# Second expert layer as three bf16 products for the first 31 blocks, with the last batch's attention tail placed ahead of the blocks and the last norms reordered

**Profile.** How to read it: one execution, slowest core, us unless ns; L and a number is a source line. 1 busy time by engine, 2 the same in 40 slices (tenths; PEclk the granted TensorE clock), 3 DMA queues, 4 the chain that set the end, 5 groups by cost and what they waited for, 6 DMA issues and landing times.

```text
span 317.9 us, 8016 instructions
## 1 busy us (share of the span) xinstructions
PE 262.3 (83%) x2500; PEld 191.0 (60%) x2538; DVE 215.7 (68%) x700; ACT 163.0 (51%) x357; POOL 144.0 (45%) x195
## 2 busy tenths in 40 slices
PE   7939999999999998889768759799999999998000
PEld 3803566656565755545434348789898989897000
DVE  4868888988888888699977524372268222898480
ACT  4603666676767666547435634235545445455401
POOL 9391322222022402007377802347788744667641
PEclk9975999999999999999999959799999999999655
DMA  6660019073494959912011121113322324602221
GB/s 215 166 168 36 0 36 236 2 202 64 122 227 86 194 93 200 189 33 70 20 42 52 43 70 44 33 38 92 86 61 68 88 67 139 197 28 68 81 69 33
DMA packets 38371, 29.88 MB, mean 94 GB/s; under 512 B 2998, under 2 KB 33718, under 8 KB 38332
## 3 DMA queue, kind: packets, MB, share of 16 engines
q1 hardware_dynamic: 35836, 24.22, 34.3%
q0 software_dynamic: 2496, 5.15, 4.8%
HBM read 12.42 MB, written 14.85 MB: 86 GB/s over the span
## 4 chain that ended last, share of the span: by engine, by line
PE 59%; DVE 19%; issue 7%; POOL 5%; ACT 3%; DMA 3%; another core or an unknown queue 1%; SPq 0%; POOLq 0%; ACTq 0%; DVEq 0%
PE pO L1435 13%; DVE nm L808 7%; PE pO L1237 6%; PE pS L1224 6%; PE pR L1205 5%; PE pS L1418 4%; PE pS L1420 3%; PE pS L1419 3%; POOL xg L544 2%; PE pS L1413 2%; DVE qT L798 2%; PE pS L1179 2%; PE pS L1185 2%; PE pS L1181 2%; PE pS L1180 2%
## 5 line engine op out<-in xcount | busy, mean ns | idle before, releaser
L698 ACT ACTIVATE e_ring<-pS 128x512 f32<-128x512 f32 x128 | 74.5, 600 | 60.0 <-PE pS L1224 59.5
L808 DVE TENSOR_REDUCE nm<-pR 128x2 f32<-128x512 f32 x128 | 84.0, 685 | 13.3 <-remote 11.0
L554 POOL DMA_INDIRECT yg<-y_sb,y_to x46 | 45.7, 993 | 43.3 <-DVE y_to L1036 24.9
L1435 PE MATMUL pO<-w_f,e_ring 128*128 x368 | 52.3, 286 | 0.0
L1224 PE MATMUL pS<-qT,kD 128*128 128x256 bf16 x256 | 49.4, 277 | 2.0 <-ACT e_ring L698 1.3
L1205 PE MATMUL pR<-kD,qT 128*128 128x512 bf16 x106 | 43.1, 408 | 7.4 <-DMA kD<-kT 4.3
L544 POOL DMA_INDIRECT xg<-x1w,posu x32 | 32.4, 1014 | 30.8 <-issue 24.6
L1435 PEld LDWEIGHTS pO<-w_f,e_ring 128*128 128x128 f32 x368 | 45.2, 194 | 0.5
L1030 DVE TENSOR_TENSOR xs_lo<-pS,xs_hi 128x128 bf16<-128x128 f32 x46 | 13.1, 285 | 47.8 <-ACT xs_hi L733 47.7
L749 ACT ACTIVATE e_ring<-pS 128x512 f32<-128x512 f32 x46 | 27.4, 597 | 29.6 <-PE pS L1420 28.5
L1418 PE MATMUL pS<-xs_hi,w_hi 128*128 128x128 bf16 x184 | 35.6, 226 | 2.5 <-DVE xs_lo L1030 1.0
(11 more groups left out here) (220 smaller groups left out, 502.4 us busy)
## 6 DMA issues: line engine op xcount, KB each, us to landing
xg<-blank SPq DMA_DIRECT2D x7, 780.0 KB, 10.1
x_row<-xg SPq DMA_DIRECT2D x46, 65.0 KB
kD<-kT SPq DMA_DIRECT2D x32, 64.0 KB, 2.1
wst<-w SPq DMA_DIRECT2D x2, 1024.0 KB, 6.2
kD<-yg SPq DMA_DIRECT2D x3, 512.0 KB, 5.6
xg<-blank SPq DMA_DIRECT2D x1, 1105.0 KB, 17.0
xg<-blank SPq DMA_DIRECT2D x1, 1040.0 KB, 12.7
xT_f<-xT SPq DMA_DIRECT2D x4, 256.0 KB, 11.2
```

Source lines behind the costliest of these rows:

```text
L554: nc.gpsimd.indirect_dma_start(out=yg[k], out_offset=bass.IndirectOffsetOnAxis(ap=y_to[:, b:b + 1], axis=0), in_=y_sb[:, b % Y_RING, :], i ...
L698: nc.scalar.activation(e_ring[:, h // 2 % 4, h % 2].rearrange("p c t -> p (c t)"), pS[:, h % 2, :], ACT.Exp, scale=SCALE).then_inc(exp_don ...
L808: V.tensor_reduce(nm[:, tc, h:h + 2], pR[:, u % 2, :].rearrange("p (h t) -> p h t", t=T), AX_X, ALU.max, negate=True).then_inc(max_done, 1)
L1435: last = mm(bank, g_f[:, b % G_RING, m * P:(m + 1) * P], w2_f[:, bass.ds(e, 1), m, :].rearrange("p a d -> p (a d)"), start=False, stop=(m ...
```

**Starting point.**

| what | value |
|---|---|
| time, median of 3 runs | 319.11 us (317.98 to 319.71) |
| the profiled execution: time, span | 320.11 us, 317.9 us |
| busy: TensorE, VectorE, ScalarE, GpSimd | 262.3, 215.7, 163.0, 144.0 us |
| 190 to 200 us: TensorE busy, VectorE busy, granted clock | 8.44 us, 3.88 us, 0.94 |
| 200 to 210 us: the same | 9.15 us, 5.30 us, 0.83 |
| 250 to 260 us: the same | 9.95 us, 2.89 us, 1.00 |
| 230 to 240 us: GpSimd busy | 8.79 us |
| TensorE's idle time ahead of the first block's transposing at 185.08 us | 3.48 us, ended by the load of the rows (x_row) |
| second layer (L1435) of the first and the last block starts | 191.7 us, 292.82 us |
| eviction of the last block (y_sb) starts, takes | 293.81 us, 0.29 us |
| write of the last block (yg) runs, in the chain | 297.44 us, for 2.32 us |

**Task.**

```python
# x: 8 batches x 256 tokens x 128 features, float32
x = _layernorm(x + attention(x))              # 16 heads of depth 8, with rotation
logits = x @ Wg + bg
top2_vals, top2_idx = top_k(logits, 2)        # 2 of 8 experts for each token
scores = softmax(top2_vals)
h = gelu(x @ W1[e] + b1[e])                   # 128 -> 512, exact gelu
y = h @ W2[e] + b2[e]                         # 512 -> 128
out = layer_norm(x + sum_over_2(scores * y), gamma, beta)
return _layernorm(x + out)
```

**Modification.** In the first 31 blocks the gelu's output is split by VectorE into a bf16 high and low half (`split_hidden`), and the second layer is twelve bf16 products instead of four float32 ones, one block later in TensorE's order (`finished`). w2 is split likewise on GpSimd (`split_second`) between the halves of attention steps 3 and 4; the other 15 blocks keep float32. The last batch's attention tail (`TAIL_FIRST`) runs ahead of the first block instead of between the blocks. GpSimd makes three of the last norms' deviations after the last block's write instead of among the last blocks, and the last four tiles' output is normalised by VectorE instead of ScalarE. A few pieces in the order lists of attention steps 6 and 7 (`SIXTH`, `LAST_VECTOR`) change places; that part of the diff is cut.

```diff
--- before.py
+++ after.py
@@ -45,6 +45,7 @@
 SPARE = 2 + SBLK[0] * P
 X_RING, S_RING, G_RING, Y_RING = 6, 3, 4, 8
 BROWS = 34
+H_RING = 3
 
 
 EARLY = {}
@@ -140,6 +141,8 @@
         w1_hi = sb("w1_hi", [P, NE, HID], BF16)
         w1_lo = sb("w1_lo", [P, NE, HID], BF16)
         w2_f = sb("w2_f", [P, NE, NM, D])
+        w2_hi = sb("w2_hi", [P, NE, NM, D], BF16)
+        w2_lo = sb("w2_lo", [P, NE, NM, D], BF16)
         lg = sb("lg", [P, NT, NE])
         mx = sb("mx", [P, NT, NE])
         ix = sb("ix", [P, NT, NE], U32)
@@ -167,6 +170,8 @@
         emap = sb("emap", [1, SPANS, MAPW], I32)
         e_of = sb("e_of", [P, SPANS, MAPW])
         umap = sb("umap", [1, SPANS, MAPW], I32)
+        g_hi = qT[:].rearrange("p a g t -> p (a g t)")[:, 0:H_RING * HID].rearrange("p (n h) -> p n h", h=HID)
+        g_lo = kT[:].rearrange("p a g t -> p (a g t)")[:, 0:H_RING * HID].rearrange("p (n h) -> p n h", h=HID)
         g_f = e_ring[:].rearrange("p a h c t -> p (a h) (c t)")
         y_sb = sb("y_sb", [P, Y_RING, D])
         y_got = kD[:].rearrange("p a g j t -> p (a g j t)").bitcast(F32).rearrange("p (n k d) -> p n k d", k=2, d=D)
@@ -236,6 +241,7 @@
         minus_done = sem("minus_done")
         mv2_done, rs2_done = [sem(f"mv2_done{k}") for k in range(2)], [sem(f"rs2_done{k}") for k in range(2)]
         scaled_done, y_sum_done, x1b_done, fin_done = sem("scaled_done"), sem("y_sum_done"), sem("x1b_done"), sem("fin_done")
+        g_split = sem("g_split")
         warm, bh_qk_done = sem("warm"), sem("bh_qk_done")
         out_done = [sem(f"out_done{i}") for i in range(NC + 1)]
 
@@ -256,17 +262,18 @@
...
-        TAIL = [["oT0", "oT1"], ["attT"], ["fc"], ["x3"], ["gate3"], ["rank3", "cnt1"], ["pref1"]]
+        LAST_VECTOR = ["m12", "rank2", "oT0", "m13", "cnt0", "m14", "oT1", "m15", "nB", "shB", "pref0", "fc", "bias"]
+
+        TAIL_FIRST = ["oT0", "oT1", "attT", "fc"]
+        TAIL = [["n3"], ["x3"], ["gate3"], ["rank3", "cnt1"], ["pref1"]]
 
         HALVES = ["k0", "k1", "q0", "q1"]
         PROLOGUE = ["k0", "k1", "q0", "q1", "k0'", "k1'", "q0'", "q1'", "v", "m0", "m1", "m2", "m3", "m4", "m5", "m6", "m7", "m8", "m9",
@@ -304,7 +311,7 @@
             return (pP if n % 4 < 2 else pO)[:, n % 2, :]
 
         def tail_bank(what):
-            return [use for unit in TAIL for use in unit].index(what) % 2
+            return (TAIL_FIRST + [use for unit in TAIL[1:] for use in unit]).index(what) % 2
 
         def last_held(s, what):
 
@@ -325,6 +332,12 @@
 
         ALL_TILES = list(range(CT))
         HALF_TILES = [ALL_TILES[:CT // 2], ALL_TILES[CT // 2:]]
+
+        def finished(b):
+
+            if b < FIRST[1]:
+                return [b - 1] if b else []
+            return [b - 1, b] if b == FIRST[1] else [b]
 
         def span_of(b):
 
@@ -509,6 +522,14 @@
                 nc.gpsimd.memset(b2_pick[32:34, :], 1.0).then_inc(ffn_const, 1)
                 pool.wait_ge(ffn_const, 8)
 
+            experts_halved = 0
+
+            def halved():
+
+                nonlocal experts_halved
+                experts_halved += 1
+                return experts_halved
+
             def split_weights(first, last):
 
                 for n in range(first, last):
@@ -518,8 +539,16 @@
                     hi, lo = w1_hi[:, n, :], w1_lo[:, n, :]
                     whole = wst[:, k, i * HID:(i + 1) * HID]
                     nc.gpsimd.tensor_copy(hi, whole).then_inc(ew_hi, 1)
-                    pool.wait_ge(ew_hi, n + 1)
+                    pool.wait_ge(ew_hi, halved())
                     nc.gpsimd.tensor_tensor(lo, whole, hi, ALU.subtract).then_inc(ew_split, 1)
+
+            def split_second(e):
+
+                if e % 4 == 0:
+                    pool.wait_ge(in_w[2 + e // 4], 16)
+                nc.gpsimd.tensor_copy(w2_hi[:, e], w2_f[:, e]).then_inc(ew_hi, 1)
+                pool.wait_ge(ew_hi, halved())
+                nc.gpsimd.tensor_tensor(w2_lo[:, e], w2_f[:, e], w2_hi[:, e], ALU.subtract).then_inc(ew_split, 1)
 
             def shift_halves(b, k):
 
@@ -582,6 +611,9 @@
                 for k in range(2):
                     shift_halves(b, k)
                     split_weights(2 * (b - 1) + k, 2 * (b - 1) + k + 1)
+                    if b >= 3:
+                        for e in range(4 * (b - 3) + 2 * k, 4 * (b - 3) + 2 * k + 2):
+                            split_second(e)
             deviation(0)
             shift_halves(NB - 3, 0)
             shift_halves(NB - 3, 1)
@@ -604,17 +636,17 @@
                 seen += 1
                 pool.wait_ge(mv2_done[k], tiles.stop)
                 nc.gpsimd.tensor_tensor(var2[:, k, tiles], mv2[:, k, tiles, 1], lc[:, LATE["eps"]][:, tiles], ALU.add).then_inc(var2_done, 1)
-                if k:
+                if k and tiles.stop < NT:
                     nc.gpsimd.tensor_tensor(minus2[:, tiles], blank[:, 0:n], mv2[:, 1, tiles, 0], ALU.subtract).then_inc(minus_done, 1)
                 pool.wait_ge(var2_done, seen)
                 nc.gpsimd.tensor_tensor(rs2[:, k, tiles], var2[:, k, tiles], lc[:, LATE["mhalf"]][:, tiles], ALU.pow).then_inc(rs2_done[k], 1)
-                if k:
+                if k and tiles.stop < NT:
                     pool.wait_ge(rs2_done[1], part + 1)
                     pool.wait_ge(minus_done, part + 1)
                     nc.gpsimd.tensor_tensor(offset2[:, tiles], minus2[:, tiles], rs2[:, 1, tiles], ALU.mult).then_inc(offset_done, 1)
 
             for b in range(BLOCKS):
-                if b == 2:
+                if b == 0:
                     deviation(3)
                 if 7 <= b < 7 + CT:
                     send(3, [b - 7])
@@ -625,8 +657,10 @@
                 deliver(b)
                 if b in FINALS:
                     what, q = FINALS[b]
-                    if q % 2:
+                    if q % 2 and b < BLOCKS - 3:
                         norm_deviation(0 if what == "C" else 1, norm_part(q))
+            norm_deviation(0, 2)
+            norm_deviation(1, 1)
             norm_deviation(1, 2)
             for k in range(2):
                 for part in (3, 4):
@@ -748,6 +782,7 @@
                     act.wait_ge(y_mm, b + 1 - G_RING)
                 nc.scalar.activation(g_f[:, b % G_RING, :], pS[:, b % 2, :], ACT.Gelu).then_inc(gelu_done, 1)
 
+            turned(NB - 1, pR[:, tail_bank("attT"), :])
             turned_high(0)
             turned_high(1)
             gelu(0)
@@ -757,15 +792,14 @@
                 if b + 1 < BLOCKS:
                     gelu(b + 1)
                 for what in TAIL[b] if b < len(TAIL) else []:
-                    if what == "attT":
-                        turned(NB - 1, pR[:, tail_bank("attT"), :])
                     if what == "x3":
                         by_feature(NC - 1, pR[:, tail_bank("x3"), :])
-                save(b)
+                for done in finished(b):
+                    save(done)
                 if b - 2 in FINALS and FINALS[b - 2] == ("I", 1):
                     outer_norm(0)
                     outer_norm(1)
-            for q in range(2, NB):
+            for q in range(2, NB - 1):
                 outer_norm(q)
 
 
@@ -1083,12 +1117,14 @@
                     V.bn_aggr(mv2[:, 1, n, :], st2[:, 1, n, :]).then_inc(mv2_done[1], 1)
 
             def tail(what):
+                if what == "n3":
+                    normalise(NC - 1)
+                    return
                 bank = pR[:, tail_bank(what), :]
                 if what[:2] == "oT":
                     divide(NB - 1, int(what[2]), bank)
                 elif what == "fc":
                     residual(NB - 1, bank)
-                    normalise(NC - 1)
                 elif what == "gate3":
                     top_two(NC - 1, bank)
                     chosen(NC - 1)
@@ -1099,11 +1135,24 @@
                 elif what == "pref1":
                     map_blocks(1, bank)
 
+            for what in TAIL_FIRST:
+                tail(what)
             turned_low(0)
             turned_low(1)
+            def split_hidden(b):
+
+                dve.wait_ge(gelu_done, b + 1)
+                if b >= H_RING:
+                    dve.wait_ge(y_mm, b - H_RING + 1)
+                V.tensor_copy(g_hi[:, b % H_RING, :], g_f[:, b % G_RING, :]).then_inc(g_split, 1)
+                dve.wait_ge(g_split, 2 * b + 1)
+                V.tensor_tensor(g_lo[:, b % H_RING, :], g_f[:, b % G_RING, :], g_hi[:, b % H_RING, :], ALU.subtract).then_inc(g_split, 1)
+
             for b in range(BLOCKS):
                 if b + 2 < BLOCKS:
                     turned_low(b + 2)
+                if b < FIRST[1]:
+                    split_hidden(b)
                 for what in TAIL[b] if b < len(TAIL) else []:
                     tail(what)
                 if b == 21:
@@ -1117,6 +1166,12 @@
             combine(7)
             inner_norm(6)
             inner_norm(7)
+            dve.wait_ge(rs2_done[1], len(NORM_PARTS))
+            dve.wait_ge(out_done[1], 16)
+            dve.wait_ge(fin_done, NT - TC)
```

(45 more changed lines are left out.)

**After the run.** Change in run time: +5.6%.

| what | before | after |
|---|---|---|
| time, median of four runs | 318.89 us | 335.89 us (335.69 to 336.2) |
| ratio after to before, 95% interval | | 1.056 (1.051 to 1.061) |
| the profiled execution's span | 317.9 us | 333.9 us |
| busy: TensorE, VectorE, ScalarE, GpSimd | 262.3, 215.7, 163.0, 144.0 us | 275.1, 250.1, 162.1, 159.3 us |
| first eviction of a block's result (block 0) starts | 192.82 us | 198.61 us |

An eviction is ScalarE's copy of a block's result out of TensorE's accumulator. The lines from the first eviction on come from the start times of the 46 evictions (y_sb) in the two timelines. The 16.0 us between the spans add up as 5.8 - 2.4 + 11.7 - 0.8 + 1.7. The largest piece lies in the undisturbed blocks, where the change was to gain.

The account below looks back on a forecast made before the run. The prediction took TensorE to set the expert stage's pace, with VectorE becoming co-limiter. Savings of 5 us (blocks), 6.5 us (tail) and 1.5 us (end) sum to 13 us, giving 306 us, range 299 to 313.

Parts of the forecast that it names:

- A block's twelve bf16 products: Expert stage, second layer on TensorE: twelve bf16 products take about 0.66 us, where float32 took 0.95 us of a block.
- the block at 1.8 us: Undisturbed expert blocks: 1.8 us instead of 2.00, with VectorE as co-limiter; about 5 us saved over 24 blocks.
- the spacing of 0.05 to 0.06 us: TensorE in the expert stage: bf16 products follow each other at this distance, which gave the price of the twelve.
- 1.71 us a block: TensorE's share of an expert block, after falling by 0.29 us.
- a cast of 0.36 us and a subtraction of 0.69: VectorE's added work per expert block; with its present 0.58 us and gaps it comes to about 1.75 us.
- The rival named in the prediction: Expert blocks: VectorE, slowed by GpSimd, needs 2.4 us a block; other gains cut to 8 us, 323 us; slower 0.04.
- GpSimd's split of w2: Attention: the split, eight times about 1.8 us, falls into GpSimd's idle time.
- Moving its first part ahead of the blocks: Before block 0: the last batch's tail fills the 3.48 us TensorE waits for rows; 6.5 us saved in blocks 0 to 6.
- moving GpSimd's norms behind the last block's write: Kernel's end: of 3.3 us between the last eviction and the last write, about 1.5 us come back.
- the 13 us predicted: Whole kernel: total saving, the sum of 5 us, 6.5 us and 1.5 us.
- the 5 us of the blocks: Expert stage: saving over 24 undisturbed blocks at 1.8 us each.
- the 8 us of the other two parts: 6.5 us from the last batch's tail moved ahead of the blocks and 1.5 us from GpSimd's norms at the end.

**Why the prediction was wrong.**

Predicted were 306 us (299 to 313), faster than before; measured were 335.9 us, 1.056 of before.

**The main cause.** A block's twelve bf16 products were predicted at 0.66 us against 0.95 us for the four float32 ones, and the block at 1.8 us instead of 2.00. It took 2.48 us: by the timeline 1.10 us for the second layer (261.09 to 262.19 us), and 0.92 for the first (260.06 to 260.98), where 12 products at that spacing make 0.66. What set its pace was TensorE's own instruction stream: the products take w2 of an expert that is known only at run time, and each of the eight products with the high half of g had an instruction of address arithmetic ahead of it, 18 such register instructions a block instead of 14. With expert 0's w2 at a fixed address in every block, which leaves out the choice of the expert there and nothing else, the products came 0.055 instead of 0.11 us apart, the block fell to 1.73 us and the kernel from 335.9 to 323.3 us. With only the low half of w2 fixed the block took 1.98 us and the kernel 327.6 us: 0.125 us for each of the first four instructions taken away. The bf16 layer alone, put on the kernel before, cost 4.7% (4.0 to 5.4): 333.6 us. The faster blocks did not make the kernel with w2 fixed faster than before (1.017, 1.009 to 1.026): in its trace VectorE waits once for GpSimd, which fell behind, and 9.4 us pass between two evictions instead of 1.73.

**The step that failed.** The prediction priced the twelve products at the spacing of 0.05 to 0.06 us and put TensorE's instruction stream at nothing. That spacing was read from the first layer's products, where only two in three are preceded by a register instruction and which follow float32 products that keep the array busy for 0.95 us with few instructions, time in which the stream runs ahead. In the trace of before the first layer's register instructions of one line start at 240.8 to 241.6 us and their products at 241.41 to 241.92 us, a lead that shrinks from 0.6 to 0.3 us; in the trace of after the lead is 0.1 to 0.2 us. The change removed that slack together with the float32 products and added eight register instructions where there had been four. The first layer itself then slowed: its groups of three products came about 0.24 us apart in the kernel after (260.23, 260.47, 260.71 us), against 0.165 us with w2 fixed (219.14, 219.31, 219.47 us). The sum of the products itself was right: 1.71 us a block were predicted for TensorE, and with w2 fixed the block took 1.73.

The Trainium skill, "Advanced Engine Details and Errata", section Sequencer Loop, says that control instructions are executed in ucode and that other engine instructions can be read and queued meanwhile. Where this kernel's register instructions are executed no run here shows. The runs do show that running ahead hid them only as long as a block's stream was shorter than its products: with the twelve bf16 products each of the 15th to 18th cost 0.125 us, and of ten none cost anything.

**VectorE.** It was expected near its limit, with a cast of 0.36 us and a subtraction of 0.69. They took 0.43 and 0.69 us at the median, and with w2 fixed VectorE followed blocks of 1.73 us, busy for 9.36 of the 10 us from 220 to 230. This step held in the undisturbed blocks. The rival named in the prediction, a VectorE slowed to 2.4 us a block, gave a similar block time by luck, from the wrong engine. GpSimd's split of w2 was put at eight times 1.8 us in its idle time; it took 1.77 us each, and the trace has no instruction that waited for it.

**The tail of the last batch.** Moving its first part ahead of the blocks was put at 6.5 us, on the reasoning that it fills the 3.48 us in which TensorE waits for the first rows. With the whole change but the bf16 layer the eviction of block 7 came only 1.9 us sooner. The attention's last eviction (o_sb) ended 182.68 us into the span before, only 2.4 us ahead of the first rows' transposing, and the chain from it through transposes, division, projection and statistics takes 6.2 us where it runs ahead of the blocks (184.36 to 190.52 us). So the first block's rows were split at 190.43 instead of 185.87 us, 1.7 us of it because the attention itself ended later in that profile. The blocks behind it did lose their stalls (17.2 instead of 21.8 us from block 0 to block 7), and most of that paid for the late start.

**The end.** 1.5 us were expected from moving GpSimd's norms behind the last block's write. (Two of the three deviations that stand there were moved; the third stood there before.) With the whole change but the bf16 layer the write was issued sooner, at 293.22 instead of 297.44 us, but the load of the results that follows it started at 299.67 against 299.98 us. SyncE's queue held it behind an output write that needed the norms just moved back. With that write put behind the load, and still without the bf16 layer, the kernel took 314.4 us, 0.991 of before (0.987 to 0.994).

So of the 13 us predicted, the 5 us of the blocks became a loss of about 15 (333.55 - 318.19, the bf16 layer alone), and the 8 us of the other two parts came to nothing that can be told: together they gave 319.15 us, 1.004 of before (0.9996 to 1.0075).

**What to carry to other kernels.**

Before a long matmul is replaced by several short ones, count the instructions in TensorE's stream, register arithmetic for run-time addresses included, and read the spacing of short products in a stretch where nothing long runs between them. Arithmetic ahead of one operand can serve several products if they use the same address, as the low products did here. Work moved off one queue can hold back what stands behind its consumer in another: look at which transfer is queued behind it.

**What the runs showed of the hardware.**

Register arithmetic on TensorE's queue, 32 ns long in the trace, cost 0.125 us each where the stream set the pace (18 a block 2.48 us, 14 a block 1.98 us, all with the twelve bf16 products), and nothing where TensorE's matrix array did (10 or none a block, 1.73 us both times). The kernel before also has 14 a block. Its stream was 0.3 to 0.6 us ahead in the first layer, so the array's work set its 2.00 us; that it was not far from the stream's limit is an estimate from the 1.98 us.

VectorE's cast of g took 0.43 us at the median and up to 2.16 us. One of the long ones, in the kernel with w2 at a fixed address, stood beside GpSimd's writes and an addition of 1.19 us:

```profile
238.75 0.97 POOL L583 DMA_INDIRECT yg<-y_sb,y_to  x1 [0.30 <-issue]
...
239.06 2.16 DVE L1147 CAST qT<-e_ring 128x512 bf16<-128x512 f32 x1
...
239.74 1.19 POOL L604 TENSOR_TENSOR wst<-x1w,lc 128x512 f32<-128x512 f32 x1
```

The Trainium skill, "SBUF — State Buffer", section "Who interferes with whom", says that VectorE in one of its two-port modes, which a cast can enter, contends with GpSimd for a shared port pair, and that whoever issues second blocks fully. This trace agrees as far as the cast ends only after the addition (241.22 against 240.93 us); that it is the port was not tried apart.
